# Four chained attention layers on 8 cores: denominators of the last block summed by fours on VectorE, layer one's last tile in two halves, and part of the output projection as three rounded products

### Which function is being tuned?

```python
N, C, H, D = 1024, 256, 8, 32          # per image: 32x32 positions, 256 channels
# layers 0 and 1 (GroupNorm, then attention over 256 channels, residual)
h = group_norm(x, 32 groups)
attn = softmax(q(h)^T k(h) * C**-0.5)
x = x + conv1x1(v(h) attn^T, wp, bp)
# layer 2 (no norm, 32-wide q and k)
x = softmax(q^T k) applied to v * gamma + x
# layer 3 (8 heads of 32 channels)
q, k, v = split(tokens @ w_proj + b_proj)
attn = softmax(q k^T * D**-0.5, axis=keys)
res = attn @ v                           # (N, 256)
out = res @ w_out + b_out + tokens
```

### What was edited?

Four things change.

- In block 3 and the last two steps before it (pairs 10 to 14, steps 20 to 29) VectorE instead of GpSimd adds the pairs. For the pairs 10 and 11, and 12 and 13, it also adds one pair's sum to the first buffer of the next, so that TensorE makes denominators once for four steps. Step 30 is added to the sum of steps 28 and 29. In all 13 groups of denominators are left of the sums instead of 15, and at the end the denominators of step 30 alone are gone.
- For the blocks 0 to 2 GpSimd and ScalarE round `out_w` and the divided heads to a high and a low part, and each float32 product of the projection (6 of 8) becomes three fp32r products. The last block's two stay as they were.
- Layer one's last value tile is made in two halves of 256 columns, the second in bank 4; VectorE's addition and statistics follow by halves.
- The statistics have one entry more for this tile.

```diff
...
 SUM_AT = 4
+QUADS = range(5, 7)
+QUAD_AT = 6
+ALONE_FROM = 5
 DIVIDE_AT = 3
 DIVIDE_PARTS = 4
+OUT_W_AT = 8
+HEADS_AT = 6
 ROWS_AT = 5
...
...
-        stats = sb("stats", [P, CT, NCH, 6])
+        stats = sb("stats", [P, CT, NCH + 1, 6])
         mv = sb("mv", [P, CT, 2])
...
...
         heads_raw = probs[:, 2, 0:CH]
+        out_w_both, heads_both = v_w2, (h_hi, h_lo)
         rden3 = sb("rden3", [P, CH])
...
...
         ring3_full, ring3_free, pv3_made, pv3_copied = sem("ring3_full"), sem("ring3_free"), sem("pv3_made"), sem("pv3_copied")
-        sum3_done, sum3_used, den3_made = sem("sum3_done"), sem("sum3_used"), sem("den3_made")
+        sum3_pool, sum3_dve, sum3_used, den3_made = sem("sum3_pool"), sem("sum3_dve"), sem("sum3_used"), sem("den3_made")
         inverted, heads_div, proj_made, out_done, stored = (sem(n) for n in ("inverted", "heads_div", "proj_made", "out_done", "stored"))
+        proj_hi, proj_lo = sem("proj_hi"), sem("proj_lo")
...
...
         O_BIAS_BANK = 7
+        LAST_BANK = 4
+        def last_parts(l, ch, mt):
+            whole = (6 + mt, (0, TCH))
+            return [(6 + mt, (0, TCH // 2)), (LAST_BANK, (TCH // 2, TCH))] if l == 0 and ch == NCH - 1 and mt == CT - 1 else [whole]
...
...
-        def sum_pairs(s):
-            return range((s - SUM_AT) // 2, (s - SUM_AT) // 2 + 1) if s >= SUM_AT and s % 2 == 0 else range(0)
+        SUMS = []
+        for _k in range(STEPS3 // 2 - 1):
+            if _k // 2 not in QUADS:
+                SUMS.append((2 * _k + SUM_AT, _k))
+            elif _k % 2:
+                SUMS.append((4 * (_k // 2) + QUAD_AT, _k))
+        def sums_at(s):
+            return [g for g, (at, _) in enumerate(SUMS) if at == s]
+        def sums_through(n):
+            return sum(k < (n + 1) * NT // 2 for _, k in SUMS)
+        def sum_used(s):
+            return [k for _, k in SUMS].index(s // 2) + 1
+        def carried(k):
+            return k % 2 == 1 and k // 2 in QUADS
+        def alone(k):
+            return k // 2 >= ALONE_FROM
+        def dve_adds(k):
+            return sum(carried(i) + alone(i) for i in range(k + 1))
+        def pair_added(k):
+            return (sum3_dve, dve_adds(k)) if alone(k) else (sum3_pool, k + 1)
...
...
-            def weigh(l, ch, mt, keys, tiles=(0, TCH)):
+            def weigh(l, ch, mt, keys, tiles=(0, TCH), bank=None):
...
...
                 for jt in keys:
-                    ins = mm3(banks[:, 6 + mt, at], halves(v_both, full, jt, tile(mt)), [turned[:, ch, part, jt, at] for part in range(2)],
+                    ins = mm3(banks[:, 6 + mt if bank is None else bank, at], halves(v_both, full, jt, tile(mt)), [turned[:, ch, part, jt, at] for part in range(2)],
                               jt == 0, jt == NT - 1)
-                if keys[-1] == NT - 1 and tiles[1] == TCH:
+                if keys[-1] == NT - 1 and (tiles[1] == TCH or len(last_parts(l, ch, mt)) > 1):
                     ins.then_inc(acc_made[l], 1)
...
...
                     weigh(l, 1, 0, all_keys)
-                    weigh(l, 1, 1, all_keys)
+                    for bank, tiles in last_parts(l, 1, 1):
+                        weigh(l, 1, 1, all_keys, tiles, bank)
...
...
-            def denominators(k):
-                n, at = k // (NT // 2), k % (NT // 2)
-                pe.wait_ge(sum3_done, k + 1)
-                if k == 0:
+            def denominators(g):
+                k = SUMS[g][1]
+                n = k // (NT // 2)
+                if g == 0:
                     pe.wait_ge(unit_full, qk_before(len(UNITS)))
-                if at == 0 and n:
+                first, last = g == 0 or SUMS[g - 1][1] // (NT // 2) < n, n < BLK - 1 and g + 1 == sums_through(n)
+                pe.wait_ge(*pair_added(k))
+                if g + 1 == len(SUMS):
+                    pe.wait_ge(sum3_dve, dve_adds(k) + 1)
+                if first and n:
                     pe.wait_ge(inverted, (DIVIDE_PARTS - 1) * (n - 1) + 1)
-                ins = add_denominators(2 * k, at == 0, at == NT // 2 - 1)
+                ins = add_denominators(2 * k, first, last)
                 ins.then_inc(sum3_used, 1)
...
-                pe.wait_ge(heads_div, groups[-1] * NCH + ch + 1)
+                last = groups[-1] * NCH + ch
+                if last < BLK - 1:
+                    pe.wait_ge(proj_lo, last + 2)
+                else:
+                    pe.wait_ge(heads_div, BLK)
                 if ch:
...
                 for group in groups:
-                    ins = mm(proj_bank(t), out_w[:, group, tile(t)], heads[:, group, chunk(ch)], start=group == 0, stop=group == NG - 1)
+                    if group * NCH + ch < BLK - 1:
+                        ins = mm3(proj_bank(t), halves(out_w_both, full, group, tile(t)), halves(heads_both, full, group, chunk(ch)), group == 0, group == NG - 1)
+                    else:
+                        ins = mm(proj_bank(t), out_w[:, group, tile(t)], heads[:, group, chunk(ch)], start=group == 0, stop=group == NG - 1)
                 if groups[-1] == NG - 1:
...
...
                     weigh3(s - 1)
-                for k in sum_pairs(s):
-                    denominators(k)
+                for g in sums_at(s):
+                    denominators(g)
                 if jt == ROWS_AT and n + 1 < BLK:
...
             project(0, 0, range(NG))
-            denominators(STEPS3 // 2 - 2)
-            add_denominators(STEPS3 - 2, False, False)
+            denominators(len(SUMS) - 1)
             pe.wait_ge(ring3_free, ring("score", STEPS3 - 1, HG - 1)[0] + 1)
...
...
                     if before % 2:
-                        act.wait_ge(sum3_done, before // 2 + 1)
+                        act.wait_ge(*pair_added(before // 2))
+                    elif carried(before // 2 + 1):
+                        act.wait_ge(sum3_dve, dve_adds(before // 2) + 1)
                     else:
-                        act.wait_ge(sum3_used, before // 2 + 1)
+                        act.wait_ge(sum3_used, sum_used(before))
                 for hd in range(HG):
...
...
                 unit_entire(n)
+            def round_heads(n):
+                act.wait_ge(heads_div, n + 1)
+                run(h_hi[:, n // NCH, chunk(n % NCH)], heads[:, n // NCH, chunk(n % NCH)], ACT.Copy).then_inc(proj_hi, 1)
             for s in range(STEPS3):
...
                 exp3(s)
+                if s == OUT_W_AT:
+                    act.wait_ge(out_w_loaded, DMA)
+                    run(out_w_both[0][:, :, :], out_w[:, :, :], ACT.Copy).then_inc(proj_hi, 1)
+                if n and jt == HEADS_AT:
+                    round_heads(n - 1)
                 if jt == 0 and n:
...
...
                 both, other = (probs3[s % PB3].rearrange("p h n -> p (h n)") for s in (2 * k, 2 * k + 1))
-                tt(both, both, other, ALU.add).then_inc(sum3_done, 1)
+                tt(both, both, other, ALU.add).then_inc(sum3_pool, 1)
...
-            for k in range(STEPS3 // 2 - 1):
+            def split_out_weights():
+                pool.wait_ge(proj_hi, 1)
+                tt(out_w_both[1][:, :, :], out_w[:, :, :], out_w_both[0][:, :, :].bitcast(F32), ALU.subtract).then_inc(proj_lo, 1)
+            def split_heads(n):
+                at = n // NCH, chunk(n % NCH)
+                pool.wait_ge(proj_hi, n + 2)
+                pool.wait_ge(heads_div, n + 1)
+                tt(h_lo[:, at[0], at[1]], heads[:, at[0], at[1]], h_hi[:, at[0], at[1]].bitcast(F32), ALU.subtract).then_inc(proj_lo, 1)
+            for k in range(2 * ALONE_FROM):
                 sum_pair(k)
+                if k == OUT_W_AT // 2:
+                    split_out_weights()
                 if k % (NT // 2) == 1 and k > 1:
                     divide_heads(k // (NT // 2) - 1)
+                if k % (NT // 2) == 2 and k > 2:
+                    split_heads(k // (NT // 2) - 1)
+            split_heads(BLK - 3)
+            divide_heads(BLK - 2)
+            split_heads(BLK - 2)
...
...
             def normalise(l):
-                dve.wait_ge(stats_made, (l + 1) * CT * NCH)
+                dve.wait_ge(stats_made, (l + 1) * CT * NCH + l)
                 for t in range(CT):
-                    nc.vector.bn_aggr(mv[:, t, :], stats[:, t, :, :].rearrange("p a s -> p (a s)")).then_inc(mv_made[l], 1)
+                    parts = NCH + (l if t == CT - 1 else 0)
+                    nc.vector.bn_aggr(mv[:, t, :], stats[:, t, 0:parts, :].rearrange("p a s -> p (a s)")).then_inc(mv_made[l], 1)
                 dve.wait_ge(gmean_made, l + 1)
...
...
-                dve.wait_ge(acc_made[l], ch * CT + mt + 1)
-                stt(out=xa[:, mt, chunk(ch)], in0=banks[:, 6 + mt, :], scalar=o_b[:, l, mt:mt + 1], in1=xa[:, mt, chunk(ch)],
-                    op0=ALU.add, op1=ALU.add).then_inc(x_new[l], 1)
+                for part, (bank, tiles) in enumerate(last_parts(l, ch, mt)):
+                    dve.wait_ge(acc_made[l], ch * CT + mt + 1 + part)
```

(39 more changed lines are left out.)

### What does the profiler show before the change?

One profiled execution on the slowest core, in us unless ns is written; L12 is line 12 of the kernel. 1 busy time (PEld: TensorE's weight loads), 2 busy tenths in 40 slices (PEclk: granted clock), 3 DMA queues, 4 the chain that ended last, 5 costly groups with the idle time before them and its releaser, 6 DMA issues.

```text
span 350.3 us, 4778 instructions; the slowest of 8 cores (349.2 to 350.3 us)
## 1 busy us (share of the span) xinstructions
PE 338.5 (97%) x1854; PEld 235.2 (67%) x1854; DVE 217.7 (62%) x353; ACT 168.0 (48%) x309; POOL 157.1 (45%) x95
## 2 busy tenths in 40 slices
PE   8999999999999999999799999999999999999994
PEld 6788887888888878878599767744445545333331
DVE  3375689454956894636975389498777877501032
ACT  1252555210725653324874314666554657588710
POOL 1111656300016563002892616467655567789920
PEclk9999999999999999999999999999999999999998
DMA  6830000000000000000000045568100000000002
GB/s 186 283 82 0 1 2 0 3 0 0 2 0 0 2 2 2 0 0 2 0 2 1 0 98 118 123 158 196 35 0 0 2 1 2 0 2 2 0 30 92
DMA packets 7239, 12.49 MB, mean 36 GB/s; under 512 B 1616, under 2 KB 2832, under 8 KB 7216
## 3 DMA queue, kind: packets, MB, share of 16 engines
q1 hardware_dynamic: 6736, 11.64, 12.4%
q0 software_dynamic: 192, 0.39, 0.5%
q10 hardware_dynamic: 288, 0.15, 0.2%
HBM read 4.80 MB, written 1.05 MB: 17 GB/s over the span
## 4 chain that ended last, share of the span: by engine, by line
PE 84%; DVE 11%; ACT 2%; issue 1%; ACTq 0%; DVEq 0%
PE banks L392 33%; PE banks L732 10%; PE banks L743 9%; PE banks L705 6%; PE banks L545 5%; PE banks L750 4%; PE banks L618 3%; DVE full_max L1195 2%; PE banks L772 2%; DVE row_max L1193 2%; DVE half_max L1290 2%; PE banks L666 2%; DVE turned L1201 1%; PE banks L476 1%; PE banks L417 1%; PE banks L668 1%
## 5 line engine op out<-in xcount | busy, mean ns | idle before, releaser
L1290 DVE TENSOR_REDUCE half_max<-banks 128x1 f32<-128x512 f32 x96 | 59.4, 680 | 20.0 <-PE banks L705 20.0
L392 PE MATMUL banks<-turned,v_hi 128*128 128x512 f32 (+1 forms) x224 | 62.4, 365 | 0.0
L1030 POOL TENSOR_TENSOR rden<-den,neg_one 128x1 f32<-128x1 f32 x24 | 13.0, 540 | 84.8 <-ACT probs L881 84.8
L732 PE MATMUL banks<-turned 97*128 97x512 f32 x128 | 48.3, 422 | 0.3 <-ACT h L984 0.3
L1032 POOL TENSOR_TENSOR probs<-probs,rden 128x1024 f32<-128x1024 f32 x24 | 45.4, 1894 | 1.9
L392 PEld LDWEIGHTS banks<-turned,v_hi 128*128 128x128 f32 x224 | 39.2, 189 | 6.4 <-issue 0.7
L732 PEld LDWEIGHTS banks<-turned 97*128 97x128 f32 x128 | 23.2, 189 | 27.7 <-issue 13.0
L392 PE MATMUL banks<-turned,v_lo 128*128 128x512 f32 (+1 forms) x112 | 40.3, 360 | 0.0
L881 ACT ACTIVATE probs<-banks,bias 128x1024 f32<-128x1024 f32 x24 | 26.8, 1116 | 28.1 <-DVE bias L1196 25.2
L705 PE MATMUL banks<-turned 96*128 96x512 f32 x96 | 39.7, 419 | 0.5 <-DVE half_max L1290 0.3
L1201 DVE TENSOR_TENSOR turned<-banks,turned 128x512 fp32r<-128x512 f32 x48 | 30.8, 683 | 13.2 <-ACT turned L887 13.2
(11 more groups left out here) (177 smaller groups left out, 639.5 us busy)
## 6 DMA issues: line engine op xcount, KB each, us to landing
turned<-u_lo SPq DMA_DIRECT2D x24, 64.0 KB, 2.0
turned<-v_lo SPq DMA_DIRECT2D x12, 128.0 KB, 2.4
turned<-v_hi SPq DMA_DIRECT2D x12, 128.0 KB, 2.3
turned<-u_hi SPq DMA_DIRECT2D x18, 64.0 KB, 2.0
xa<-in_x SPq DMA_DIRECT2D x2, 512.0 KB, 5.7
raw<-in_w SPq DMA_DIRECT2D x4, 256.0 KB, 5.5
raw<-in_w SPq DMA_DIRECT2D x2, 512.0 KB, 6.9
out<-xa SPq DMA_DIRECT2D x4, 256.0 KB, 2.8
```

The costliest lines, as they stand in the source:

```text
L392: ins = mm(dst, lhs[i], rhs[j], start=first and n == 0, stop=last and n == 2)
L732: mm(dst, stacks[g][1][0:ST + 1, jt // TCH, hd, tile(jt % TCH)], stacks[g][0][0:ST + 1, ch, hd, :], start=True, stop=True).then_inc(ring3_ ...
L1290: nc.vector.tensor_reduce(half_max[:, n % 2, m // NCH, m % NCH:m % NCH + 1], max_bank(c), AX_X, ALU.max).then_inc(max3_done, 1)
```

### What were the times without the change?

| what | value |
|---|---|
| time, median of 3 runs | 352.18 us (351.81 to 352.85) |
| profiled execution: its time, its span | 352.14 us, 350.3 us (core 4; all cores 349.2 to 350.3) |
| busy share of the span: PE, DVE, ACT, POOL | 97%, 62%, 48%, 45% |
| granted TensorE clock, by core | 0.995 to 0.999 |
| chain that ended last | PE 84%, DVE 11%, ACT 2%, issue 1% |
| step of the last block on TensorE | scores 1.13 us, values 0.99 us; every second step a group of denominators too |
| DVE, last 30 us of the steps (304.5 to 334 us) | three instructions, 1.7 us |

### What happened to the run time?

The edit hardly moved the run time (+0.43%).

The changed kernel is slower than the kernel before, slightly but clear of the noise: 353.85 us (353.21 to 354.38, 13 runs) against 352.50 us (351.30 to 354.11, 13 runs), ratio 1.0043, 95% interval 1.0028 to 1.0057. By the ratio that is 1.5 us more (1.35 us by the two medians), where 3.5 us less was forecast; the time lies above the range.

The account below looks back on a forecast made before the run. The prediction took TensorE's chain to bound the last layer's end: 2.6 us from denominators and 1.6 from the projection make 4.2, less about 0.4 given back and 0.3 for ScalarE, net 3.5; forecast 348.6 us, range 347.8 to 350.3.

Parts of the forecast that it names:

- That the chain stays on TensorE, so that what leaves it comes off the time: Last layer's steps to its end: waits stay on TensorE, so removed work, 4.2 us, shortens the time unless a helper is late.
- the rival that an addition takes VectorE as long as GpSimd, 4.58 us: VectorE's eight additions end about 14 us after the last denominators want them: 362 us; slower by over 0.3% had chance 0.03.
- That the heads would be ready 0.2 us before they are wanted: Before the projection: block 2's heads are divided, rounded and split some 0.2 us before the projection wants them.
- Two groups of denominators less through the fours, one at the end, 2.6 us: Last layer's denominators on TensorE: two groups go with the fours, one at the end, 0.86 us each, saving 2.6 us.
- the 0.3 us that the prediction took off for ScalarE's extra work: Last layer's steps: ScalarE, nearly full with four exps, has 0.6 us more at two places; 0.3 us of gain taken off.
- 1.6 us in the projection, 0.4 given back: Projection: three fp32r products (0.69 us) replace a float32 one (0.96), six times, saving 1.6 us; VectorE's late end returns about 0.4.
- The eight additions on VectorE at 2.3 us, not GpSimd's 4.58: Last layer: eight VectorE additions of 2048 elements take 2.3 us each, 18.4 us in a nearly idle stretch of 26 us.
- Layer one's halves at zero: Layer one's end: halves can win 0.15 us, but twice as many products cost about as much, so zero.

### Why was the prediction wrong?

The main cause of the measured outcome: the rounded and split heads of the third block (block 2), which the new projection needs, come 2.9 us after TensorE is ready for them, because GpSimd's division and split of them stretch from 2.6 to 5.8 us beside VectorE's additions; and that idle time lowers TensorE's clock on some of the cores, five of eight in the profiled execution, for the work behind it. The first took away what the change had won, the second made a loss of it. With the same work, but that block's inversion ahead of VectorE's additions and its rounding two steps earlier, the kernel took 0.9886 of the time before (349.29 us); as changed it took 1.0043.

- **That the chain stays on TensorE, so that what leaves it comes off the time.** The prediction had as its condition that no helper becomes late, but gave a late helper no price, apart from the rival that an addition takes VectorE as long as GpSimd, 4.58 us; it gave a slower kernel a chance of 0.03. In the changed kernel the chain leaves TensorE for 12 us, for VectorE's sums, GpSimd's division and its split.
- **That the heads would be ready 0.2 us before they are wanted.** This is the step that failed. Its working is not written out; it fits the durations that each engine has when it works alone, 1.3 us for the division and 1.3 for the split. They took 3.24 and 2.53 us, 3.2 us more together, because VectorE was adding 2048 elements at the same time. With VectorE's last sums held back until the split was done they took 1.29 and 1.28 us, and the heads were ready 0.24 us before TensorE wanted them, as reckoned: the sum was right for engines that do not meet, and wrong for these. The queue order had used up all other slack: block 2's reciprocal and second transpose stood behind two additions, and came 6 us after the first transpose. Putting them first, without any less work, brought the wait down to 1.4 us, though the split took 3.29 us, and the kernel to 0.9955 of the time before.
- **No price for an idle TensorE.** The prediction had no term for the clock. Behind the 2.9 us wait the granted clock of a 7 us stretch was 0.56 on the slowest core, 7, and 1.00 on core 4, and the same eight pieces of work (six fp32r products, two groups of denominators) took 6.2 us for 3.6. With twelve useless products in the gap, and the projection starting as late, every core of the profiled execution kept 1.00 there and the kernel took 0.9990 of the time before instead of 1.0043: the clock's share is 1.9 us, about 0.9 us uncertain by the two intervals.
- **Two groups of denominators less through the fours, one at the end, 2.6 us.** Right in its mechanism. With the projection left in float32 the kernel was 2.5 us faster than before by the ratio, 2.0 by the medians. On core 7 of the changed kernel step 22 to the projection's due time took 24.1 us, before (core 4) 25.6: 1.5 us of 1.7; the 0.2 us that lack are within the 0.3 us that the prediction took off for ScalarE's extra work, and the scores of step 26 took 1.30 us for 1.12. At the end the denominators took 1.9 us for 2.7.
- **1.6 us in the projection, 0.4 given back.** The term was too large. With the heads on time, six fp32r products took 1.57 us where the two float32 ones had taken 1.92, not the 1.38 of 0.23 us each; the sum of such gains, with VectorE's inversion (3.35 us from the last denominators to the last products, before 3.71) now the chain there, is 0.9 us. The kernel with heads on time and the one with float32 products differ by 0.44% or 1.5 us in their ratios, 1.0 us in their medians, each with an interval of ±0.3 to 0.4% and on different chips; so the gain of the rounded products is read from the traces and not shown by the times.
- **The eight additions on VectorE at 2.3 us, not GpSimd's 4.58.** Right for one alone: 2.29 us. The working given for it was a 512 one of 0.69 us, and four times that would be 2.8. The last one took 3.26 us, behind GpSimd's division.
- **Layer one's halves at zero.** Right in the sum: 0.4 us won behind the tile, where 0.15 was reckoned, and 0.3 us lost up to its end, and late in the kernel the median core stands at the same time as before, 308.8 us.

The account, put together from single cores of several traces and from ratios: 1.5 us won by the fours, 1.7 us in what follows (0.8 from the denominators, 0.9 from the projection), 2.9 us lost in the wait, 1.9 us by the clock, together 1.6 us slower; measured 1.5. Without the clock's part 0.3 us would be left of the gain, and the kernel with the gap filled was 0.1% faster than before, within its interval of ±0.2%.

### What carries over to other kernels?

A chain of helpers that runs just in time on three engines is to be reckoned with their durations beside what the other engines do then, not with those of an engine alone, and what ends such a chain belongs ahead of bulk work in an in-order queue. When an operation moves from GpSimd to VectorE, ask what GpSimd still has to do beside it. A wait of TensorE of some us can cost twice, here 2.9 us and then 1.9 us by the clock, so slack ahead of the critical engine can be worth more than the work it took to win it; where a wait can't be avoided, work that only keeps the engine busy can pay, here 1.9 us.

### What did the runs show of the hardware?

- A VectorE addition with two inputs in SBUF (2.29 us alone) and a GpSimd operation with two inputs in SBUF (1.28 us alone) do not share: the one that begins second ends about 1.15 us (GpSimd) or 2.15 us (VectorE) after the other's end. Seen in both directions: 3.24 and 3.29 us for GpSimd where it began second, 3.06, 3.26 and 3.40 us for VectorE. The trace shows the time of being held up as a longer instruction and not as a wait. This agrees with the Trainium skill, SBUF — State Buffer, section "Who interferes with whom": a VectorE instruction with two SBUF inputs contends with a GpSimd instruction that reads SBUF, and the pair of ports is an exclusive lock.
- After a wait of 2.9 or 3.0 us the granted clock was lower for some of the following work on cores 1, 2, 3, 5 and 7 of the profiled execution, and not on 0, 4 and 6, which had the same wait. On core 7 it was 0.50 from 336 to 342 us, the lower of the two levels, 1.2 instead of 2.4 GHz, and a fp32r product of 512 columns followed the one before by 0.43 us instead of 0.23. On core 5 the six products behind the wait still took 1.67 us and only the denominators after them 3.53 us for 1.90. Behind a wait of 1.4 us all 8 cores of the profiled execution kept 1.00. The Trainium skill, TensorE: Matmul & The Clock Gate, section "What's actually happening", has an idle TensorE fall to 1.2 GHz; these two levels are the ones seen here. Why three of the eight cores were spared is not settled by these runs.
